# Six more scan inputs of a decoder layer on VectorE, without the spread by TensorE, in new orders

## The chip, the cores and the metric

The program runs on one core of a Trainium2 chip. The metric is the device time of one execution in microseconds (us). A core has TensorE (PE in the profile; PEld is its weight load), VectorE (DVE), ScalarE (ACT), GpSimd (POOL) and SyncE (SP), which here only issues DMAs. Each engine works through its own list of instructions in order and waits on semaphores where it needs another engine's result. SBUF is the on-chip memory with 128 partitions, PSUM the smaller one that TensorE writes into.

## The reference

One decoder layer over 16 sequences of 64 tokens with 128 features, in float32: a Mamba block, a cross attention and a gated feed-forward net, each followed by `x = layernorm(x + part(x))`. What matters here:

```
xz  = x @ W_in_o + b ; x_proj, z_proj = halves of xz       # 256 channels each
xm, zm = halves of x_proj @ W_in_i
xc  = silu(causal_conv4(xm)) ; dt, B, C = split(xc @ W_xp)  # 128, 16, 16
delta = softplus(dt @ W_dt + b_dt)
h_t = exp(delta_t * A) * h_(t-1) + (delta_t * xc_t) * B_t   # 256 channels x 16 states
y_t = sum over the 16 states of h_t * C_t, + D_skip * xc
out = ((y * silu(zm)) @ W_out_i * sigmoid(z_proj)) @ W_out_o + b
attention: l2-normed q, k; score = (q.k)^2; v = ctx @ Wv.T + bv; out = (score @ v) @ Wo.T + bo
ffn: silu(x@w1) * (x@w2), then gelu(@h1), gelu(@h2), @w3, with scales per column
```

## The kernel before, in words

Everything is held transposed, features on the partitions, tokens along the free dimension. The 1024 tokens are cut into 4 blocks of 256 tokens (4 sequences). A block goes through the Mamba part, then the attention, then the feed-forward net; the engines work on several blocks at once.

The recurrence has 256 channels times 16 states, that is 4096 rows, per token. A block's recurrence is cut into 8 **steps** (step s belongs to block s // 8, so there are 32). A step holds 128 partitions (16 states x 8 channels) by 1024 elements (4 groups of 8 channels x 256 tokens). For each step:

- `exponents` and `decay` make exp(delta * A) in PSUM. In block 0 TensorE spreads delta over the states and ScalarE takes the exponential; from step 8 on delta's rows are stored to HBM (`delta_store`) and come back replicated (`delta_fetch`, 512 KB each, ring of 3 buffers `delta_rep`), and ScalarE takes four exponentials of 128x252 (L1008).
- `scan_in` makes (delta * xc) * B in the step's slot of `state` (ring of 4 slots). In two ways. With a **spread**, TensorE writes the replicated rows of `du` = delta * xc into two PSUM banks (L707, 4 matmuls), and VectorE multiplies each with the B rows (L1171, two instructions of 128x512: one input in PSUM, one, `bc_rows`, in SBUF). Or by DMA: `du` is stored to HBM (`du_store`), fetched replicated (`du_fetch`, 512 KB, ring of 4 buffers `du_rep`), and GpSimd multiplies (L1323, one 128x1024). Steps 0 to 7, 12, 18 and 24 go the first way (`IN_ON_DVE`), the other 21 the second.
- `scan` is one instruction of VectorE (L1178) over the slot, in place.
- `scan_out` multiplies the state by the C rows on GpSimd (L1332) into `prod` (ring of 3).
- `mamba_sum` sums over the states on TensorE (L760) into a PSUM bank.

After the eighth sum of a block, VectorE adds the skip term and gates (`mamba_y`, L1209 and L1212), TensorE multiplies (`gate_out`, L771), and so on through `proj_out`, the norms (`norm_var` L787 on TensorE, `norm_scale` L1042 and L1044 on ScalarE, `norm_apply` on VectorE), `query`, `attend`, `attend_out`, `attn_out`, `gate_up` (L853), `hid1` and `hid2` (L867) and `down` (L881). `values` (L744 and L747) makes v: a matmul of `ones` with `bvT` puts the bias into the bank, two more add ctx @ Wv.T. For blocks 0 and 1 the residual is added by a matmul with the identity (L842 and in `down`), for (2, b) and (3, b) in `ADD_ON_DVE` by VectorE (`residual`, L1248). In that table the first number is the norm (2 attention, 3 feed-forward) and the second the block, so block 3's two are still added by TensorE.

What sets the order: `ORDER` holds one list of words per engine, written out (`kind:block` or `kind:step`), and each engine issues in that order. `HOME` says which of the 4 PSUM work banks each tile uses; a fill waits until the bank's tenant before it has been read. ScalarE's functions live in tables, and a function that is not in the loaded one costs a table load (L902), so the order decides how many there are: 35.

## Time and profile before

| | before |
|---|---|
| median of 3 runs | 220.98 us (220.96 to 222.82) |
| profiled execution | 222.47 us, of which the span is 220.7 us |
| TensorE busy | 197.7 us (90%) |
| GpSimd busy | 140.5 us (64%), nearly all between 20 and 159 us |
| ScalarE busy | 156.8 us (71%) |
| VectorE busy | 138.9 us (63%) |
| DMA moved | 33.9 MB |

The span is what the profiler records from the first to the last instruction; 1.8 us of the profiled execution lie around it, and that execution is 1.5 us above the median of the three runs. A share over the whole span misleads here: until about 160 us the recurrence runs beside everything else, after that only the attention and the feed-forward net of the last two blocks are left, almost all of it on TensorE.

### The profile page before, as it was taken

The numbers are of one execution on the slowest core, as the hardware profiler recorded it, in microseconds if no ns is written. First come the engines' busy times: TensorE is split into PE (matmuls) and PEld (weight loads), VectorE is DVE, ScalarE is ACT, GpSimd is POOL, SyncE is SP. The second block draws the span as 40 slices with busy tenths as digits, with TensorE's granted clock in tenths as the row PEclk, the third lists the DMA queues.
The fourth block names the chain that finished last, engine by engine and source line by source line (L and its number), as shares of the span: only waits on it lengthen the run. The fifth ranks groups of instructions, "written<-read, shape, count | busy, mean of one in ns | idle before, by whom it ended". The sixth has DMA issues, their size and how long they took to land.

```text
span 220.7 us, 4560 instructions
## 1 busy us (share of the span) xinstructions
PE 197.7 (90%) x1754; PEld 147.6 (67%) x1754; DVE 138.9 (63%) x180; ACT 156.8 (71%) x290; POOL 140.5 (64%) x74
## 2 busy tenths in 40 slices
PE   8899699879879597999999899999999969899991
PEld 6688457557545365787568667887577848688880
DVE  2888999899879957979666775927455300122001
ACT  4169845789999986899997988899628455631253
POOL 9902989899999999979999969997700000000000
PEclk9999999999999979999999999999999999999999
DMA  6995149999789589999879699930000000000001
GB/s 174 400 454 219 40 129 245 252 247 248 169 232 298 188 180 233 260 223 244 215 174 232 182 240 236 255 83 3 3 0 24 3 0 4 0 0 0 3 0 48
DMA packets 12057, 33.87 MB, mean 153 GB/s; under 512 B 1540, under 2 KB 4996, under 8 KB 11908
## 3 DMA queue, kind: packets, MB, share of 16 engines
q1 hardware_dynamic: 12036, 33.59, 56.9%
q8 instruction: 14, 0.23, 0.5%
q14 instruction: 7, 0.06, 0.1%
HBM read 31.12 MB, written 2.46 MB: 152 GB/s over the span
## 4 chain that ended last, share of the span: by engine, by line
PE 63%; ACT 11%; DVE 10%; POOL 6%; issue 4%; DMA 4%; SPq 0%; DVEq 0%; POOLq 0%; ACTq 0%
PE work L867 26%; POOL prod L1332 4%; DMA delta_rep<-delta_scratch 4%; PE work L760 4%; PE work L853 4%; PE work L707 3%; DVE state L1178 3%; PE work L816 3%; PE work L787 3%; PE work L832 3%; PE work L655 3%; ACT decay L1008 2%; ACT L902 2%; PE work L589 2%; PE work L771 2%
## 5 line engine op out<-in xcount | busy, mean ns | idle before, releaser
L1332 POOL TENSOR_TENSOR prod<-state,bc_rows 128x1024 f32<-128x1024 f32 x32 | 75.1, 2362 | 5.0 <-DVE state L1178 3.7
L1178 DVE TENSOR_TENSOR_SCAN state<-decay,state 128x1024 f32<-128x1024 f32 x32 | 72.1, 2277 | 3.3 <-POOL state L1323 2.9
L1323 POOL TENSOR_TENSOR state<-du_rep,bc_rows 128x1024 f32<-128x1024 f32 x21 | 49.4, 2363 | 3.2 <-DVE state L1178 2.2
L902 ACT ACT_TABLE_LOAD x35 | 44.9, 1283 | 1.3 <-PEq L1397 0.7
L1008 ACT ACTIVATE decay<-delta_rep,neg_a 128x252 f32<-128x252 f32 x96 | 39.5, 463 | 1.6 <-DVE state L1178 1.2
L867 PE MATMUL work<-hid_b,mat 128*128 128x256 f32 x128 | 28.8, 381 | 0.8 <-ACT mat L1066 0.8
L867 PE MATMUL work<-hid_a,mat 128*128 128x256 f32 x128 | 29.0, 381 | 0.1
L867 PEld LDWEIGHTS work<-hid_b,mat 128*128 128x128 f32 x128 | 24.1, 190 | 5.2 <-ACT mat L1066 1.2
L867 PEld LDWEIGHTS work<-hid_a,mat 128*128 128x128 f32 x128 | 24.1, 190 | 4.1 <-DVE hid_a L1280 0.5
L760 PE MATMUL work<-prod,mat 128*32 128x256 f32 x256 | 18.6, 387 | 0.8 <-ACT mat L1066 0.5
L1171 DVE TENSOR_TENSOR state<-work,bc_rows 128x512 f32<-128x512 f32 x22 | 14.0, 684 | 6.8 <-PE work L707 6.7
L853 PE MATMUL work<-x,mat 128*128 128x256 f32 x64 | 15.8, 388 | 0.8 <-DVE hid_a L1280 0.6
L853 PEld LDWEIGHTS work<-x,mat 128*128 128x128 f32 x64 | 11.6, 189 | 4.4 <-DVE hid_a L1280 2.0
L1233 DVE TENSOR_TENSOR final<-work,root_ffn 128x256 f32<-128x256 f32 x4 | 1.7, 425 | 18.6 <-ACT root_ffn L1044 18.6
L1082 ACT ACTIVATE hid_b<-work,vec 128x256 f32<-128x256 f32 x16 | 6.7, 470 | 8.0 <-PE work L867 7.8
L1272 DVE TENSOR_TENSOR mat<-work,rq 128x128 f32<-128x128 f32 x8 | 2.0, 286 | 16.2 <-PE work L832 16.2
L707 PE MATMUL work<-du,spread_one 64*128 64x256 f32 x88 | 11.9, 391 | 0.2 <-issue 0.2
L760 PEld LDWEIGHTS work<-prod,mat 128*32 128x32 f32 x256 | 6.0, 108 | 9.0 <-issue 5.1
L1013 ACT ACTIVATE decay<-decay 128x1008 f32<-128x1008 f32 x8 | 7.9, 995 | 5.4 <-PE decay L694 5.3
L1082 ACT ACTIVATE hid_a<-work,vec 128x256 f32<-128x256 f32 x16 | 6.7, 470 | 6.6 <-PE work L867 6.5
L655 PE MATMUL work<-xc,wxd 128*128 128x256 f32 x32 | 9.6, 452 | 1.7 <-ACT bc_small L990 1.5
L1280 DVE SCALAR_TENSOR_TENSOR hid_a<-up,work 128x512 f32<-128x512 f32 x8 | 5.5, 683 | 8.6 <-PE work L881 5.5
(128 smaller groups left out, 312.5 us busy)
## 6 DMA issues: line engine op xcount, KB each, us to landing
delta_rep<-delta_scratch SPq DMA_DIRECT2D x24, 512.0 KB, 7.5
du_rep<-du_scratch SPq DMA_DIRECT2D x21, 512.0 KB, 8.4
mat<-mats SPq DMA_DIRECT2D x1, 2560.0 KB, 13.2
du_scratch<-du SPq DMA_DIRECT2D x8, 128.0 KB
delta_scratch<-delta SPq DMA_DIRECT2D x6, 128.0 KB
bc_rows<-bc_scratch SPq DMA_DIRECT2D x6, 128.0 KB, 5.0
mat<-mats SPq DMA_DIRECT2D x1, 520.0 KB, 5.5
kv<-ctxT SPq DMA_DIRECT2D x1, 512.0 KB, 6.8
```

Of the source, the lines that this page charges most:

```text
L655: i = mm(tile(("dl", b))[:, c * T:(c + 1) * T], wxd[:, k, c * P:(c + 1) * P], xc[b % XC_KEEP][:, k, :], start=(k == 0), stop=(k == CH - 1))
L707: i = mm(tile(("r", s, h))[:, e * T:(e + 1) * T], spread_one[rows, e * ROUNDS + r, :, :].rearrange("p n i -> p (n i)"), du[b % KEEP][rows, ...
L760: i = mm(y[q * 32:(q + 1) * 32, c * T:(c + 1) * T], gather, prod[s % PROD_RING][:, q, :], start=(n == 0), stop=(n == STEPS - 1), skip_grou ...
L853: i = mm(tile((key, b, j))[:, n * T:(n + 1) * T], m(w)[:, (2 * j + n) * P:(2 * j + n + 1) * P], x2[b % 2][:, :], start=True, stop=True)
L867: i = mm(tile((key, b, j))[:, n * T:(n + 1) * T], w[:, k, c:c + P], src[:, k, :], start=(k == 0 and n == 0), stop=(k == FT - 1), skip_grou ...
L902: nc.scalar.preload_act_table_set(name)
L1008: i = act_(later(decay[:, s % DA_RING, q:q + 1, :]), later(delta_rep[k % DELTA_RING][:, q:q + 1, :]), ACT.Exp, scale=rate)
L1082: i = act_(dst[:, 2 * j + n, :], tile((key, b, j))[:, n * T:(n + 1) * T], ACT.Gelu, scale=scale[:, 2 * j + n:2 * j + n + 1])
L1171: i = vec_.tensor_tensor(slot(s)[:, HALVES * h:HALVES * (h + 1), :], tile(("r", s, h))[:, :].rearrange("p (e t) -> p e t", e=2), b_rows(b, ...
L1178: vec_.tensor_tensor_scan(h, decay[:, s % DA_RING, :, :].rearrange("p q t -> p (q t)"), h, 0.0, ALU.mult, ALU.add).then_inc(scanned, 1)
L1323: nc.gpsimd.tensor_tensor(slot(s), du_rep[k % DU_RING][:, :, :], b_rows(b, QUADS), ALU.mult).then_inc(in_ready, 1)
L1332: nc.gpsimd.tensor_tensor(prod[s % PROD_RING][:, :, :], slot(s), bc_rows[b % KEEP][:, 1, None, :].broadcast_to([P, QUADS, T]), ALU.mult).t ...
```

## The change

Steps 10, 13, 16, 19, 23 and 27 get their scan input on VectorE from rows replicated by DMA: one instruction of 128x1024 whose two inputs, `du_rep` and `bc_rows`, are both in SBUF. The steps that used a spread after block 0 (12, 18, 24) go to GpSimd, so GpSimd makes 18 instead of 21 and TensorE spreads only for block 0. `du_fetch` runs for 24 steps instead of 21, in the same ring of 4, and `du_store` of block 0 goes. The bias of the values of blocks 1 to 3 is added by VectorE in PSUM instead of by a matmul, block 3's two residuals move to VectorE, the bias matmul of block 0 uses the identity. All five orders and the bank table are new.

```diff
-IN_ON_DVE = (0, 1, 2, 3, 4, 5, 6, 7, 12, 18, 24)
+IN_ON_DVE = (0, 1, 2, 3, 4, 5, 6, 7, 10, 13, 16, 19, 23, 27)
+IN_BY_SPREAD = (0, 1, 2, 3, 4, 5, 6, 7)
-ADD_ON_DVE = ((2, 0), (2, 1), (2, 2), (3, 0), (3, 1), (3, 2))
+BIAS_ON_DVE = (1, 2, 3)
+ADD_ON_DVE = ((2, 0), (2, 1), (2, 2), (3, 0), (3, 1), (3, 2), (2, 3), (3, 3))
...
     "act": """
-        decay:30 decay:31 query:2 hid2:1:0 hid2:1:1 attend:2:0 attend:2:1 query_norm:2 norm_var:2:2
+        decay:29 attend:2:0 decay:30 decay:31 hid2:1:0 hid2:1:1 attend:2:1 query_norm:2 norm_var:2:2
...
             def du_fetch(s):
                 b, n = divmod(s, STEPS)
-                k = len(on_pool(0, s))
+                k = len(fetched(0, s))
                 wait_du_stored(sp, b, n // ROUNDS)
                 if k >= DU_RING:
-                    sp.wait_ge(in_ready, k - DU_RING + 1)
+                    wait_scan_in(sp, fetched(0, s)[k - DU_RING])
...
             def values(b):        # TensorE
                 wait_bank_free(pe, ("v", b))
-                mm(tile(("v", b))[:, 0:TILES * P].rearrange("p (t n) -> p t n", t=TILES), ones,
-                   m("bvT")[:, None, :].broadcast_to([P, TILES, P]), start=True, stop=False, skip_group_check=True)
+                alone = b in BIAS_ON_DVE
+                if not alone:
+                    mm(tile(("v", b))[:, 0:TILES * P].rearrange("p (t n) -> p t n", t=TILES), ident,
+                       m("bvT")[:, None, :].broadcast_to([P, TILES, P]), start=True, stop=False, skip_group_check=True)
...
             def scan_in(s):       # VectorE
                 if s >= RING:
                     dve.wait_ge(product, s - RING + 1)
+                if s not in IN_BY_SPREAD:
+                    k = len(fetched(0, s))
+                    dve.wait_ge(du_loaded[k % DU_RING], 16 * (k // DU_RING + 1))
+                    vec_.tensor_tensor(slot(s), du_rep[k % DU_RING][:, :, :], b_rows(b, QUADS), ALU.mult).then_inc(in_ready_dve, 1)
+                    return
...
             def values(b):        # VectorE
                 wait_filled(dve, ("v", b))
+                if b in BIAS_ON_DVE:
+                    both = tile(("v", b))[:, 0:TILES * P].rearrange("p (t n) -> p t n", t=TILES)
+                    vec_.tensor_tensor(both, both, m("bvT")[:, None, :].broadcast_to([P, TILES, P]), ALU.add).then_inc(biased, 1)
+                    dve.wait_ge(biased, BIAS_ON_DVE.index(b) + 1)
                 dve.wait_ge(rk_ready, b + 1)
```

What the new orders do at three places. First VectorE, from scan 14 of block 1 to the end of `mamba_y:1` (line numbers of the new kernel are some 30 higher). Before:

```order
L1178 SCALAR_TENSOR_TENSOR state<-decay,state 128x1024 x2
L1171 TENSOR_TENSOR state<-work,bc_rows 128x512 x2
L1272 TENSOR_TENSOR mat<-work,rq 128x2x64 x2
L1209 SCALAR_TENSOR_TENSOR work<-xc,vec,work 128x256 x2
L1212 TENSOR_TENSOR yg<-work,mgate 128x512
L1248 TENSOR_TENSOR work<-work,x 128x256
```

Now, from scan 15 on:

```order
L1207 SCALAR_TENSOR_TENSOR state<-decay,state 128x1024
L1281 TENSOR_TENSOR work<-work,x 128x256
L1196 TENSOR_TENSOR state<-du_rep,bc_rows 128x1024
L1212 TENSOR_SCALAR ssk<-work 128x32
L1215 RECIPROCAL rk<-ssk 128x32
L1221 TENSOR_TENSOR work<-work,mat 128x256
L1232 TENSOR_TENSOR vmask<-work,rk 128x16x8 x2
L1275 SCALAR_TENSOR_TENSOR x_0<-work,b_centred,root_attn 128x256
L1242 SCALAR_TENSOR_TENSOR work<-xc,vec,work 128x256 x2
L1245 TENSOR_TENSOR yg<-work,mgate 128x512
```

The scan input of step 18 by spread (L1171, the work bank) is gone, that of step 16 from `du_rep` (L1196) stands in its place, and `key_norm:1`, the bias (L1221) and block 0's second norm come ahead of `mamba_y:1`.

Second GpSimd, from scan output 13 to the scan outputs of block 2 (steps 13 to 18). Before:

```order
L1332 TENSOR_TENSOR prod<-state,bc_rows 128x1024 x3
L1323 TENSOR_TENSOR state<-du_rep,bc_rows 128x1024 x3
L491 TENSOR_TENSOR du<-delta,xc 128x256
L1332 TENSOR_TENSOR prod<-state,bc_rows 128x1024
L1323 TENSOR_TENSOR state<-du_rep,bc_rows 128x1024
L1332 TENSOR_TENSOR prod<-state,bc_rows 128x1024 x2
```

Now:

```order
L1365 TENSOR_TENSOR prod<-state,bc_rows 128x1024 x4
L513 TENSOR_TENSOR du<-delta,xc 128x256
L1356 TENSOR_TENSOR state<-du_rep,bc_rows 128x1024 x2
L513 TENSOR_TENSOR du<-delta,xc 128x256
L1365 TENSOR_TENSOR prod<-state,bc_rows 128x1024 x2
L1356 TENSOR_TENSOR state<-du_rep,bc_rows 128x1024 x2
```

GpSimd makes two scan inputs (17, 18) ahead of scan output 16 instead of three, and both `du` of block 3 stand early.

Third ScalarE in the last part, from block 3's scores (before) or `hid2:2:0` (now) to the gate of its feed-forward net (`up`). Before:

```order
L1066 ACTIVATE attn_rest<-work 128x512 x2
L902 ACT_TABLE_LOAD
L1057 ACTIVATE rq<-work,vec 128x256
L1059 ACTIVATE rq<-rq 128x256
L1033 ACTIVATE sq_attn<-work,b_centred 128x256
L1042 ACTIVATE root_attn<-work,vec 128x256
L1044 ACTIVATE root_attn<-root_attn 128x256
L902 ACT_TABLE_LOAD
L1082 ACTIVATE hid_a<-work,vec 128x256 x4
L1073 ACTIVATE up<-work 128x512 x2
```

Now:

```order
L1106 ACTIVATE hid_a<-work,vec 128x256 x2
L926 ACT_TABLE_LOAD
L1081 ACTIVATE rq<-work,vec 128x256
L1083 ACTIVATE rq<-rq 128x256
L926 ACT_TABLE_LOAD
L1106 ACTIVATE hid_a<-work,vec 128x256 x2
L1057 ACTIVATE sq_attn<-work,b_centred 128x256
L926 ACT_TABLE_LOAD
L1066 ACTIVATE root_attn<-work,vec 128x256
L1068 ACTIVATE root_attn<-root_attn 128x256
L926 ACT_TABLE_LOAD
L1097 ACTIVATE up<-work 128x512 x2
```

Four table loads stand where two stood; the whole list has 39 instead of 35, two of the four added ones ahead of the end of the recurrence and two behind it.

## Rows read from the trace of the kernel before

**Rows 1.** The page, busy time of each engine over the span.

```profile
PE 197.7 (90%) x1754; PEld 147.6 (67%) x1754; DVE 138.9 (63%) x180; ACT 156.8 (71%) x290; POOL 140.5 (64%) x74
```

**Rows 2.** Busy time by stretch; the first row names the columns.

```profile
core 0: us, PE busy (x) PEld busy (x) DVE busy (x) ACT busy (x) POOL busy (x), PEclk, DMA share, GB/s
20.00:161.00 141.00, 127.87 (x1274) 90.52 (x1271) 113.17 (x123) 118.59 (x226) 129.88 (x61) 0.99 0.76 189
...
33.00:148.00 115.00, 104.19 (x945) 74.65 (x942) 92.71 (x104) 99.83 (x196) 109.03 (x50) 0.99 0.90 223
50.00:85.00 35.00, 29.92 (x356) 19.41 (x355) 28.92 (x39) 32.65 (x67) 34.65 (x17) 0.95 0.85 220
85.00:124.00 39.00, 36.53 (x356) 26.83 (x354) 30.28 (x31) 34.13 (x68) 36.69 (x18) 1.00 0.93 225
```

**Rows 3.** The page, costliest groups: us busy, mean ns, idle before and its releaser.

```profile
L1332 POOL TENSOR_TENSOR prod<-state,bc_rows 128x1024 f32<-128x1024 f32 x32 | 75.1, 2362 | 5.0 <-DVE state L1178 3.7
L1178 DVE TENSOR_TENSOR_SCAN state<-decay,state 128x1024 f32<-128x1024 f32 x32 | 72.1, 2277 | 3.3 <-POOL state L1323 2.9
L1323 POOL TENSOR_TENSOR state<-du_rep,bc_rows 128x1024 f32<-128x1024 f32 x21 | 49.4, 2363 | 3.2 <-DVE state L1178 2.2
L902 ACT ACT_TABLE_LOAD x35 | 44.9, 1283 | 1.3 <-PEq L1397 0.7
L1008 ACT ACTIVATE decay<-delta_rep,neg_a 128x252 f32<-128x252 f32 x96 | 39.5, 463 | 1.6 <-DVE state L1178 1.2
...
L1171 DVE TENSOR_TENSOR state<-work,bc_rows 128x512 f32<-128x512 f32 x22 | 14.0, 684 | 6.8 <-PE work L707 6.7
...
L1248 DVE TENSOR_TENSOR work<-work,x 128x256 f32<-128x256 f32 x6 | 2.6, 426 | 0.7 <-PE work L881 0.7
```

**Rows 4.** Timeline of VectorE: start us, us, what, idle before it and its releaser.

```profile
49.21 2.28 DVE L1178 TENSOR_TENSOR_SCAN state<-decay,state 128x1024 f32<-128x1024 f32 x1
...
57.13 1.29 DVE L1171 TENSOR_TENSOR state<-work,bc_rows 128x512 f32<-128x512 f32 x2 [0.84 <-PE work L707]
...
81.47 1.29 DVE L1171 TENSOR_TENSOR state<-work,bc_rows 128x512 f32<-128x512 f32 x2 [2.71 <-PE work L707]
...
85.41 0.69 DVE L1212 TENSOR_TENSOR yg<-work,mgate 128x512 f32<-128x512 f32 x1
...
108.25 1.29 DVE L1171 TENSOR_TENSOR state<-work,bc_rows 128x512 f32<-128x512 f32 x2 [0.92 <-PE work L707]
```

**Rows 5.** The chain that ended last, pieces: start us, us, what.

```profile
12.50 1.99 PE work L655 x8
...
33.69 0.86 PE work L707 x8
...
76.67 3.61 PE work L655 x8
...
129.31 0.86 PE work L780 x4
...
156.57 0.44 PE work L747 x4
...
159.44 0.61 PE work L760 x8
...
213.64 1.28 ACT L902
```

**Rows 6.** Timeline, first microseconds: GpSimd, and VectorE's line L1124 in short (ns min/median/max).

```profile
5.79 2.08 POOL L1305 TENSOR_TENSOR spread_a<-vec,neg_a 128x1024 f32<-128x1024 f32 x1 [0.26 <-DVE neg_a L1116]
7.80 0.62 POOL L1314 COPY wbc<-mat 128x512 f32<-128x512 f32 x1
...
6.96 1.54 DVE L1124 SCALAR_TENSOR_TENSOR conv_start<-taps_in,bf,vec 128x64 f32<-128x64 f32 x2
...
L1124 DVE SCALAR_TENSOR_TENSOR conv_start<-taps_in,bf,vec x2: 626/806/987, 7.0 to 7.9; 128x64 f32<-128x64 f32 x2
```

**Rows 7.** Lines L491 and L1323 in short: ns min/median/max, first and last start.

```profile
L491 DVE TENSOR_TENSOR du<-delta,xc x2: 424/424/425, 15.0 to 15.4; 128x256 f32<-128x256 f32 x2
...
L1323 POOL TENSOR_TENSOR state<-du_rep,bc_rows x21: 2345/2360/2392, 37.4 to 148.2; 128x1024 f32<-128x1024 f32 x21
...
DMA to landing us min/median/max: 4.9/8.4/13.1
```

**Rows 8.** Timeline: GpSimd's last outputs of blocks 1 and 3, SP's last fetch.

```profile
74.64 6.98 POOL L1332 TENSOR_TENSOR prod<-state,bc_rows 128x1024 f32<-128x1024 f32 x3
...
154.17 4.69 POOL L1332 TENSOR_TENSOR prod<-state,bc_rows 128x1024 f32<-128x1024 f32 x2 [1.30 <-PE work L760]
...
139.93 0.77 SPq L533 DMA_DIRECT2D du_rep<-du_scratch  x1
```

**Rows 9.** Timeline of ScalarE behind its last table load.

```profile
214.94 0.47 ACT L1042 ACTIVATE root_ffn<-work,vec 128x256 f32<-128x256 f32 x1
```

More of the change, by code:

```diff
@@ L227, in emptied_in @@
     if kind == "scan_in":
-        return [("r", at[0], h) for h in range(HALVES)]
+        return [("r", at[0], h) for h in range(HALVES)] if at[0] in IN_BY_SPREAD else []
     one = {"conv": "xm", "query": "q", "query_norm": "ssq", "key_norm": "ssk", "values": "v", "gate_out": "oi"}
@@ L398, in wait_du_stored @@
         def wait_du_stored(eng, b, c):
-            eng.wait_ge(du_stored[b % KEEP, c], 16 * (b // KEEP + 1))
+            eng.wait_ge(du_stored[b % KEEP, c], 16 * len([o for o in range(b % KEEP, b + 1, KEEP) if stores_du(o, c)]))
         def wait_bank_free(eng, key):
@@ L413, in on_dve, with spread_by_pe, fetched, stores_du @@
             return [s for s in range(first, last) if s in IN_ON_DVE]
+        def spread_by_pe(first, last):
+            return [s for s in range(first, last) if s in IN_BY_SPREAD]
+        def fetched(first, last):
+            return [s for s in range(first, last) if s not in IN_BY_SPREAD]
+        def stores_du(b, c):
+            return len(fetched(STEPS * b + ROUNDS * c, STEPS * b + ROUNDS * (c + 1))) > 0
         def by_dma(first, last):
@@ L421, in by_pe, with fetched_for_dve @@
             return [s for s in range(first, last) if s not in DELTA_BY_DMA]
+        def fetched_for_dve(first, last):
+            return [s for s in fetched(first, last) if s in IN_ON_DVE]
         def stores_delta(b, c):
```

172 lines of the change are left out of this document (88 added, 84 removed).

## The prediction

> **What bounds the kernel now.** I read the busy times first: TensorE 197.7 us of 220.7, everything else under 157 [rows 1]. That says TensorE, but it is an average over two parts. The chain shows the seam: the last sum over the states ends at 159.44 + 0.61 = 160.05 us [rows 5], and the 60.7 us behind it are nearly all TensorE. In the first part, from 20 to 161 us, the busy times are GpSimd 129.9, TensorE 127.9, ScalarE 118.6 and VectorE 113.2 of 141 us [rows 2]. The costliest groups say what GpSimd does: 32 outputs and 21 scan inputs of 2.36 us each [rows 3]; what idle time it has comes from waits for a scan (3.7 and 2.2 us). So in the first part a ring runs: scan input, scan on VectorE (2.28 us), output on GpSimd, sum on TensorE, with no engine much below 80%. A gain on one engine passes on only as far as the other three let it. The DMA queues are no idle reserve either: from 33 to 148 us their share is 0.90, between 85 and 124 us 0.93 [rows 2].
>
> **The profiled execution** took 222.47 us, span 220.7. The sum below is against it. It lies 1.49 us above the median of 220.98. Part of that may be a stretch in which TensorE ran slow: eight matmul records of L655 took 3.61 us at 76.67 and 1.99 us at 12.50, and the granted clock from 50 to 85 us is 0.95 [rows 2, 5]. That is 1.6 us; I take it as belonging to this execution and carry the 1.49 us over to the median.
>
> **The change, part by part.**
>
> TensorE. It loses three spreads of 0.86 us (2.6), three bias matmuls and two identity matmuls of 0.43 us each (half of the 0.86 us of two like matmuls): 2.15 [rows 5]. Together 4.7 us, of which 2.6 + 1.3 = 3.9 come ahead of the last sum. The two 128-column matmuls of values:3 (0.44 us, rows 5) move behind it, so 4.3 us leave the first part and the second gets 0.44 and loses one identity matmul of 0.43. The other identity matmul, block 3's in `down`, stands while ScalarE still works on its input; I count nothing for it. What replaces it, an addition of 0.43 us on VectorE, runs beside the last table load of 1.28 us [rows 3, 5]; without that load it would cost 0.5 us at the very end.
>
> GpSimd. Three scan inputs less: 3 x 2.36 = 7.1 us. This is the largest term, if nothing takes it back.
>
> VectorE. It loses three pairs of 1.29 us and the waits for the spreads ahead of them, 0.84, 2.71 and 0.92 us: 3.9 + 4.5 = 8.4 us [rows 4]. It gets six multiplications of 128x1024. No row shows one. 256 elements take 426 ns and 512 take 684 [rows 3], so 1.01 ns an element, and 1024 take 1.20 us: 7.2 us for six. Two bias additions (256 elements, 0.43 us) fall in the first part. By this, VectorE comes out 0.3 us lighter.
>
> But the six are of a kind that VectorE hardly runs now: **both inputs in SBUF**, while GpSimd, which reads SBUF as well, is busy nine tenths of the time. What does the trace have of that kind? Two instructions at the start, L1124, with only 64 elements. The first ran from 6.96 for 987 ns, to 7.95, and GpSimd's instruction beside it ended at 5.79 + 2.08 = 7.87. The second took 626 ns, to 8.50, and GpSimd's next ended at 7.80 + 0.62 = 8.42 [rows 6]. Both end 0.08 us after GpSimd's. With GpSimd idle, `du`, also with two inputs in SBUF and four times the elements, took 424 ns [rows 7]. So such an instruction appears to wait until GpSimd's current one is through. By that a VectorE scan input waits between 0 and 2.36 us; met at a random point, 1.18 us. And if the two take turns, GpSimd's next instruction waits for VectorE's: between 0 (no row shows it) and 1.20 us. I take 1.18 and 1.20, since the ends at +0.08 us, twice, are what turns look like, and all 21 of GpSimd's inputs now lie between 2345 and 2392 ns [rows 7], as they would where nothing of that kind runs beside them. Then GpSimd pays 6 x 1.20 = 7.2 us for the 7.1 it saves: **its gain is gone**. VectorE pays 6 x 1.18 = 7.1 us more.
>
> The Trainium skill says this outright (SBUF — State Buffer, "Who interferes with whom"): a DVE instruction with two SBUF inputs contends with a GpSimd one that reads SBUF, and the second to issue blocks fully until the first is done. The trace agrees on VectorE's side with its two ends 0.08 us behind GpSimd's; on GpSimd's side no row here shows it.
>
> How this passes through the ring. Block 1: now VectorE takes from scan 8 at 49.21 to the end of `mamba_y:1` at 85.41 + 0.69 = 86.10, 36.9 us [rows 4]. It gets three new inputs (10, 13, 16) of 2.38 and one bias of 0.43, +7.6; it loses two pairs (2.6) and two waits (0.84 + 2.71): +1.4. Scan 17 then follows directly. Against that the last output of block 0 comes about a microsecond earlier, GpSimd making one input less before it. I take block 1 as even, 0. Blocks 2 and 3: GpSimd takes from 81.62 to 158.86 [rows 8]; it has 12 inputs instead of 14 (-4.7) and is held up three times, by 19, 23 and 27 (+3.6): -1.1. TensorE's relief lets it skip part of its 1.30 us wait for a sum [rows 8]: -0.6. The last sum moves by -1.7 us. VectorE's +2.4 for each further input finds idle time there (30.3 busy of 39 us, rows 2).
>
> ScalarE. 39 table loads instead of 35. Each is 1.28 us [rows 3], and the next function starts 0.02 us behind it [rows 5, 9], so 4 x 1.28 = 5.1 us, 2.6 of it in the first part, where 22 us are idle. I count nothing for these, with 34.1 of 39 us busy between 85 and 124 the cover is thin. The two behind stand around block 3's norm, where `down:2` (1.7 us) is moved in as cover; I take 0.3 us. The Trainium skill (ScalarE: Activation LUTs, "What ACT_TABLE_LOAD costs") gives a load and a drain, about 2.66 us a switch, by which the four would cost 10.6 us. The trace does not agree: the gap on the far side is 0.02 us.
>
> DMA. Three more fetches of 512 KB; at 223 GB/s for a share of 0.90 each takes 2.1 us of the queues, 6.3 us. `du_store:0` goes, early, outside the crowded stretch. The last fetch is issued at 139.93 and with the median of 8.4 us lands near 148 [rows 7, 8]. With the ring no faster than by 2 us the queues would be some 0.96 busy. I count nothing for it; it caps the gain.
>
> Sum: -1.7 + 0.3 (loads behind) + 0.44 - 0.43 = **-1.4 us**: 221.1 profiled, 219.6 us median.
>
> **The rivals.**
>
> *No collision.* VectorE and GpSimd do not hold each other up, as they do not in 21 of 21 inputs now. Then GpSimd keeps 7.1 us and TensorE's 4.3 us become the limit: -4.3 and the tail +0.3, 218.5 profiled, 217.0 median; with shorter waits (TensorE idles 13 of 141 us) down to 214. Against it stand the two ends of L1124.
>
> *DMA sets the pace.* 103.5 us of share now (0.90 x 115) and 6.3 more at the highest sustained share, 0.93, fill 118 us instead of 115: the last landing moves by +3. Now 12 us lie between it and the last sum, while decay (four of 463 ns), scan, output and sum need some 1.9 + 2.3 + 2.4 + 0.6 = 7 [rows 3, 5], so 5 of slack take it up: between -2 and +0, 220.5 median. It decides when the ring would otherwise gain more than 2 us; it does not turn the sign.
>
> *VectorE becomes the bound, slower.* Step 23's input waits for the product that GpSimd has just finished (ring of 4 slots), exactly when GpSimd starts its next instruction, so it waits a whole 2.36 us. If GpSimd, always ready, gets in first each time, all six do: 6 x 1.18 = 7.1 more on VectorE, with scans queued behind. Half of it exposed is 3.5: +2.1, and with the added loads holding up decays +1.5 more: 223 to 225, 224 median. It decides once more than about 3 us of that is exposed; VectorE would be at some 127 of 141 us.
>
> **How the numbers follow.** What a measurement here can tell from no change is about 1%, 2.2 us. Chances: the forecast 0.55, no collision 0.22, DMA 0.08, VectorE the bound 0.15. The forecast's own range is 217.5 to 221.5, about a third of it below 218.8. Faster: 0.55 x 0.35 + 0.22 x 0.9 + 0.01 = 0.40. Slower: 0.15 x 0.75 + 0.55 x 0.08 + 0.01 = 0.17. Same: 0.43. The range leaves out the far end of no collision and of the slower case: 215.5 to 223.5.
>
> **What would show it.** GpSimd's outputs and inputs with a maximum of about 3.5 us instead of 2.39, six or so of them, and the new VectorE inputs at 1.2 to 3.6 us, mean near 2.4: the collision. All at 2.36 and 1.20: none, and the time should be 217 or less. The waits for L707 at steps 12, 18, 24 gone. 39 loads of 1.28 us. The last sum near 158.4. The forecast is wrong if GpSimd has more idle time than now while VectorE has none (the third rival), or if decays wait for `delta_rep`, which they now hardly do.

## The result: 7.4% slower

The changed kernel takes 238.84 us (median of 4 runs, 237.72 to 243.81) against 221.9 us for the kernel before (4 runs beside it, 220.96 to 222.94): a ratio of 1.074, 95% interval 1.069 to 1.079. The forecast was 219.6 us, the range 215.5 to 223.5. Both were wrong, and so was the sign. A run more than 1.5% above the fastest of its kernel counts as slow (here the one at 243.81) and stays out of the ratio. The profiled execution after took 237.72 us, span 235.9.

### The profile after

The page of the changed kernel: busy time of each engine, then PEclk, the granted clock of TensorE in 40 slices of 5.9 us.

```profile
PE 199.6 (85%) x1720; PEld 147.5 (63%) x1720; DVE 150.1 (64%) x185; ACT 161.8 (69%) x294; POOL 139.2 (59%) x71
...
PEclk9999999999995589999975899999999999999998
```

TensorE ran 34 matmuls fewer than in [rows 1] and was busy 1.9 us longer: its granted clock was 0.5 in the two slices from 71 to 83 us, and 0.7, 0.5 and 0.8 in the three from 118 to 136 us. The first of these stretches begins some 6 us ahead of the first stop described below, so not all of the low clock is an effect of the stops. GpSimd lost only 1.3 us, not 7.1.

Where the time went: the last sum over the states ends at 173.86 + 1.07 = 174.93 us, against 160.05 [rows 5]. That is 14.9 of the 15.2 us; the 61.0 us behind it are those of before. Busy time by stretch:

```profile
20.00:161.00 141.00, 118.26 (x1027) 82.23 (x1025) 114.43 (x116) 110.77 (x208) 118.65 (x54) 0.92 0.77 198
```

Against the same stretch before [rows 2] every engine but VectorE is less busy: TensorE 118 for 128 us, GpSimd 119 for 130, ScalarE 111 for 119. So no engine became the bound. All of them wait. For whom, the waits say (engine and line that wait, what they wait for: us in total, times, longest):

```profile
DVE mat L1305 <- PE work L856: 16.1, 3, 8.0
...
POOL prod L1365 <- DVE state L1207: 11.3, 7, 5.3
...
PEld work L856 <- issue: 10.3, 5, 6.5
POOL prod L1365 <- PE work L784: 9.5, 4, 5.0
...
ACT zgate L992 <- PE work L668: 9.0, 1, 9.0
PE work L856 <- issue: 9.0, 3, 6.3
```

L856 is `attend_out`, 128 matmuls of 64x64, each with its weight load. "Issue" is time in which an engine waited for nothing that the profile shows. TensorE stopped there three times for 9.0 us, in the middle of a loop with no semaphore in it. The second stop, in the timeline of TensorE (start, us, what, idle before):

```profile
120.47 0.37 PE L856 MATMUL work<-mat,vmask 64*32 64x64 f32 x4
120.55 0.31 PE L856 MATMUL work<-attn_rest,vmask 64*32 64x64 f32 x1
127.16 0.43 PE L856 MATMUL work<-attn_rest,vmask 64*32 64x64 f32 x6 [6.31 <-issue]
```

Six matmuls of this stage were still to come. VectorE, which takes instructions in order, had `attend_out:1` as its next and waited 8.01 us for them, with scan 24 behind it:

```profile
113.11 6.60 DVE L1207 TENSOR_TENSOR_SCAN state<-decay,state 128x1024 f32<-128x1024 f32 x3
127.72 0.49 DVE L1305 TENSOR_TENSOR mat<-work,rq 128x128 f32<-128x128 f32 x2 [8.01 <-PE work L856]
```

In the kernel before none of the four `attend_out` stages has a stop; each takes 1.3 to 1.4 us from its first matmul's start to its last one's.

Beside this, the predicted collision is there too. VectorE's new inputs and GpSimd's two kinds of multiplication, busy us and mean ns:

```profile
L1365 POOL TENSOR_TENSOR prod<-state,bc_rows 128x1024 f32<-128x1024 f32 x32 | 77.7, 2444 | 21.0 <-DVE state L1207 11.3 <-PE work L784 9.5
L1356 POOL TENSOR_TENSOR state<-du_rep,bc_rows 128x1024 f32<-128x1024 f32 x18 | 45.0, 2516 | 1.9 <-issue 1.8 <-POOL prod L1365 0.2
L1196 DVE TENSOR_TENSOR state<-du_rep,bc_rows 128x1024 f32<-128x1024 f32 x6 | 13.1, 2178 | 0.5 <-POOL prod L1365 0.5
```

The one input that met an idle GpSimd (84.99 us) took 1.22 us, the one that started just behind a GpSimd instruction (109.35 us) 3.36, a whole instruction more. GpSimd's means were 2362 and 2363 ns [rows 3]: 32 x 82 + 18 x 153 ns = 5.4 us more, 0.9 per input.

### The profile page after: what moved, and what is told of

Its sections match the earlier page's. It is cut to its first block, busy times and chain, and to the rows that moved or that the text cites. A ratio compares the mean times of both kernels' runs of the same rounds, so it can differ in the third digit from the quotient of the medians.

```text
span 235.9 us, 4496 instructions
## 1 busy us (share of the span) xinstructions
PE 199.6 (85%) x1720; PEld 147.5 (63%) x1720; DVE 150.1 (64%) x185; ACT 161.8 (69%) x294; POOL 139.2 (59%) x71
## 4 chain that ended last, share of the span: by engine, by line
PE 54%; DVE 20%; issue 10%; ACT 8%; POOL 4%; DMA 3%; DVEq 0%; POOLq 0%; ACTq 0%; SPq 0%
PE work L891 13%; PE work L877 5%; DVE state L1207 5%; POOL prod L1365 4%; DVE xc L1172 4%; DVE state L1196 4%; PE work L856 3%; PE work L795 3%; PE work L784 3%; DMA delta_rep<-delta_scratch 3%; PE work L840 3%; PE work L729 3%; PE decay L716 3%; PE work L677 3%; PE work L905 2%
## 5 line engine op out<-in xcount | busy, mean ns | idle before, releaser
L1365 POOL TENSOR_TENSOR prod<-state,bc_rows 128x1024 f32<-128x1024 f32 x32 | 77.7, 2444 | 21.0 <-DVE state L1207 11.3
L926 ACT ACT_TABLE_LOAD x39 | 50.0, 1283 | 1.4 <-PEq L1430 0.7
L1356 POOL TENSOR_TENSOR state<-du_rep,bc_rows 128x1024 f32<-128x1024 f32 x18 | 45.0, 2516 | 1.9 <-issue 1.8
L784 PE MATMUL work<-prod,mat 128*32 128x256 f32 x256 | 19.3, 407 | 3.8 <-POOL prod L1365 2.7
L1281 DVE TENSOR_TENSOR work<-work,x 128x256 f32<-128x256 f32 x8 | 3.4, 430 | 22.9 <-PE work L905 15.0
L856 PE MATMUL work<-attn_rest,vmask 64*32 64x64 f32 x256 | 7.9, 268 | 9.0 <-issue 9.0
L877 PE MATMUL work<-x,mat 128*128 128x256 f32 x64 | 15.1, 385 | 0.3 <-issue 0.3
L1196 DVE TENSOR_TENSOR state<-du_rep,bc_rows 128x1024 f32<-128x1024 f32 x6 | 13.1, 2178 | 0.5 <-POOL prod L1365 0.5
L840 PE MATMUL work<-qmask,keys 32*64 32x256 f32 x128 | 9.4, 447 | 4.6 <-DVE qmask L1287 1.5
L856 PEld LDWEIGHTS work<-attn_rest,vmask 64*32 64x32 f32 x256 | 6.2, 123 | 9.6 <-issue 9.6
L1200 DVE TENSOR_TENSOR state<-work,bc_rows 128x512 f32<-128x512 f32 x16 | 10.1, 678 | 2.1 <-PE work L729 2.1
```

Source lines behind the costliest of these rows:

```text
L784: i = mm(y[q * 32:(q + 1) * 32, c * T:(c + 1) * T], gather, prod[s % PROD_RING][:, q, :], start=(n == 0), stop=(n == STEPS - 1), skip_grou ...
L840: i = mm(tile(("s", b, g))[e * SEQ:(e + 1) * SEQ, p * HI * SEQ:(p + 1) * HI * SEQ], keysT[b % KV_KEEP][r, t:t + SEQ], qmask[r, :, t:t + SE ...
L856: i = mm(tile(("o", b, e))[32 * g:32 * g + 32, p * SEQ:(p + 1) * SEQ], vmask[b % KV_KEEP][r, p, g, 32 * i_:32 * i_ + 32], attn[g][r, p, i_ ...
L877: i = mm(tile((key, b, j))[:, n * T:(n + 1) * T], m(w)[:, (2 * j + n) * P:(2 * j + n + 1) * P], x2[b % 2][:, :], start=True, stop=True)
L926: nc.scalar.preload_act_table_set(name)
L1196: vec_.tensor_tensor(slot(s), du_rep[k % DU_RING][:, :, :], b_rows(b, QUADS), ALU.mult).then_inc(in_ready_dve, 1)
```

## What stops TensorE: counting instructions

TensorE's program has 3597 instructions in the changed kernel, and the trace has a DMA queue of kind "instruction", q8, with 14 packets of 16 KB: 256 instructions a packet. (A program of 3835 instructions, below, had 15.) So the program comes in by DMA while it runs. I counted the matmul records up to each stop and looked up where that matmul stands in the program's list of instructions. This was done for all kernels below as well; here are the stops found, with those of the experiments. The last column has the start of q8's packet nearest to the stop and the time at which TensorE goes on:

| kernel | stage | begins at instruction | stops behind instruction | less 1221 | packet, goes on (us) |
|---|---|---|---|---|---|
| after | attend_out:0 | 979 | 1221 | 0 | 76.45, 79.34 |
| after | attend_out:1 | 1744 | 1988 | 3 x 256 - 1 | 124.33, 127.16 |
| after | attend_out:2 | 2506 | 2756 | 6 x 256 - 1 | 171.00, 173.63 |
| e6_before_small | attend_out:0 | 1223 | 1477 | 256 | 88.89, 91.46 |
| e10_six_on_gpsimd | attend_out:0 | 1087 | 1221 | 0 | 82.64, 85.63 |
| e11_before_late_edge | attend_out:2 | 2760 | 3012 | 7 x 256 - 1 | 159.11, 161.52 |
| e2_before_shift | sum 31, right behind attend_out:2 | 2741 | 3013 | 7 x 256 | 174.42, 176.91 |

(e3 stops where after does, e4 at the last two of after's.) Every stop, in both programs and at five different shifts of them, falls on the same place in every 256 instructions; I call that place the edge of a piece. And each one, those of e3 and e4 included, ends 2.3 to 3.0 us behind the start of a packet, whether the stop was 0.5 or 6.8 us long. That ties the end of the stops to the packet, as the place ties their begin to the piece. `attend_out` is 256 instructions in 1.3 us, the densest code of the kernel. In the changed kernel the first three begin 14, 11 and 5 instructions behind an edge, so the stage eats nearly a whole piece at that pace. In the kernel before, the edge falls into the middle of each stage, and the other half of the piece is slower code.

How late the next piece is depends on the DMA queues. q8's packet for the second stop does not appear from 118 to 124 us, and does between 124 and 125 (queue: packets, MB, share of 16 engines; first the six microseconds, then the one):

```profile
q1 hardware_dynamic: 493, 1.46, 103.7%
...
q1 hardware_dynamic: 61, 0.22, 93.3%
q8 instruction: 1, 0.02, 7.9%
```

Its record runs from 124.33 to 125.58 us, and TensorE goes on at 127.16; the edge ahead of the stage was passed near 118.2. What stood in front of the packet is in the timeline of the queue that SyncE feeds: six fetches of 512 KB between 111.3 and 118.6 us, each some 2 us of all queues, and a store.

```profile
111.27 2.90 SPq L569 DMA_DIRECT2D delta_rep<-delta_scratch  x2
114.26 1.19 SPq L555 DMA_DIRECT2D du_rep<-du_scratch  x2
115.51 0.56 SPq L560 DMA_DIRECT2D delta_scratch<-delta  x1
117.47 0.52 SPq L569 DMA_DIRECT2D delta_rep<-delta_scratch  x1
118.08 0.55 SPq L555 DMA_DIRECT2D du_rep<-du_scratch  x1
```

At the third stop the queues are empty (the share from 170 to 174 us is 0.02): edge near 169.7 us, stage from 170.37, packet 171.00 to 172.31, on at 173.63. So from the edge to going on there are 3.9 us here, with idle queues, and 9.0 at the second stop, and the stage has 1.3 us of work to cover it. The 3.9 us are no constant: at the same third stop, also at a share of 0.01, they are 4.3 us in e4 (stop 2.24 us) and 2.6 in e3 (0.51), and 2.3 in e11. What decides when the packet starts is thus only in part the place of TensorE, and stays open.

If this is the cause, moving the edges alone must move the loss.

## The experiments

Ratios are to the kernel before, run on the same chip.

### e1, e2: shift the edges by waits

Both kernels get more instructions at TensorE's start, 108 in the changed one, 145 in the kernel before:

```diff
                 for n in range(WARM_UP):
                     mm(bank[WORK_BANKS - 1][:, 0:T], mid[:, 0:P], mid[:, :], start=True, stop=True)
+                    for _ in range(SHIFT * (n + 1) // WARM_UP - SHIFT * n // WARM_UP):
+                        pe.wait_ge(zeroed, 1)
```

> The changed kernel with 108 more instructions of 64 bytes in TensorE's stream, all at its start: waits that are already met, put between the 18 warm-up matmuls. Nothing else differs. TensorE's program is 3597 such instructions and the instruction queue brings it in pieces of 16 KB, 256 instructions. In the changed kernel the first three attend_out stages begin at instruction 979, 1744 and 2506, that is at 211, 208 and 202 of a piece, and all three stop 3 to 7 matmuls before their end; that is one instruction in the piece each time, near 194. With 108 more they begin at 63, 60 and 54, so that the edge falls near their middle, as in the kernel before (115, 64, 36). Theory A (refills): the stops of 0.85, 6.31 and 1.81 us go to under 0.3 each, the slow clock behind them too, and the time falls from 238 to 225 to 230 us. Theory B (the collisions of VectorE's six inputs with GpSimd are what costs): the stops may move but the time stays at 236 to 239. Theory C (the new orders are slow by themselves): 238, the stops stay where they are.

Measured: 234.28 us, ratio 1.053 (1.045 to 1.062). All stops are gone. But the waits were not hidden: they lengthened the warm-up, and the first product began at 13.08 us, not 4.92. The span of 231.1 less these 8.2 us is 222.9, 13 us under the 235.9 of after: an estimate of what the place of the edge is worth, if the late start passes through in full. The expected 225 to 230 was missed by the price of the probe.

> The kernel before with 145 more such instructions at TensorE's start (waits already met, between the warm-up matmuls). Its four attend_out stages begin at 115, 64, 36 and 76 of a piece of 256 instructions; now at 4, 209, 181 and 221. Theory A (refills): the second and third attend_out now stop near their end for 1 to 6 us each as the changed kernel's do, the fourth (no transfers beside it) for under 2, and the time rises from 221 to 225 to 233 us. Theories B and C: no stop, 221 us, at most 0.5 more for the added waits.

Measured: 244.58 us, ratio 1.105 (1.097 to 1.114), well above the expected 225 to 233. The profiled run is the fastest of the four, 240.6 us; the others lie from 244.41 to 246.99. Of the 18.0 us between its span and that of before, 12.2 us are the late start (17.09 us instead of 4.91), 3.5 more are there by the first `attend_out`. Of the three expected stops one came, 1.22 us at 176.91, just behind the third stage and the 16 instructions of sum 31, at instruction 3013: the edge again. The second stage did not stop. Two large pieces of `hid2` stand ahead of it, and q8's packet came at 133.9 us, before the stage began at 135.9: I had looked at where the edge lay, not at how long TensorE takes from it to the stage. With so much of the time in the probe itself, the run settles little and was repeated more cleanly.

### e5, e6, e9: shift the edges by small matmuls

One-column matmuls take 27 ns a pair with their weight load and replace a part of the warm-up:

```diff
+                for n in range(SMALL):
+                    mm(bank[WORK_BANKS - 1][0:1, 0:1], mid[:, 0:1], mid[:, 0:1], start=True, stop=True)
...
-WARM_UP = 18
+WARM_UP = 10
+SMALL = 62
```

> The shift of 108 instructions again, for the changed kernel, without the 8.2 us that the added waits took at the start (the first matmul behind the warm-up began at 13.08 us there, not 4.92). Now 8 of the 18 warm-up matmuls are gone and 62 matmuls of one column and one row stand in their place: 108 instructions more, attend_out:0 to 2 begin at 63, 60 and 54 of a piece of 256. Theory A (refills): no stop in any attend_out, the first matmul behind the warm-up within 2 us of 4.92, and the 13 us that the first shift had gained behind its late start (235.9 against 231.1 less 8.2) show in the time: 222 to 227 us against 238. Theory B (collision) or C (orders): 234 to 239.

Measured: 229.5 us, ratio 1.034 (1.026 to 1.042), 9.3 us under after. No stop in any `attend_out`. The time is 2.5 us above the expected range, and the shortened warm-up is one reason: four matmuls of the first product took 2.07 us instead of the 1.26 of after, and the first scan starts 3.0 us later:

```profile
21.72 2.28 DVE L1207 TENSOR_TENSOR_SCAN state<-decay,state 128x1024 f32<-128x1024 f32 x1
```

(after)

```profile
24.75 2.28 DVE L1210 TENSOR_TENSOR_SCAN state<-decay,state 128x1024 f32<-128x1024 f32 x1
```

(e5.) So the 9.3 us are a lower estimate of what the stops were worth. The granted clock was low from 74 to 81 and from 115 to 122 us, and once more at 187 to 190.

> The kernel before with 84 more instructions at TensorE's start by the same small matmuls (50 of them for 8 warm-up matmuls). Its first attend_out now begins at 199 of a piece of 256 instructions, some ten behind the edge near 190 where the changed kernel's stops lie, with only small sums ahead of it; the other three begin at 148, 120 and 160, so that the edge comes in their first third. Theory A (refills): the first attend_out stops near its end for 1 to 6 us with the transfers beside it, the others hardly; the time rises from 222 to 224 to 229 us. Theories B and C: nothing stops, 221 to 223 us.

Measured: 235.1 us, ratio 1.056 (1.046 to 1.067), more than expected. **This is the deciding run**: the old kernel, its orders, transfers and arithmetic untouched, gets a stop of the new kernel's kind and size, and most of its loss, from 84 instructions at its start. The shortened warm-up alone does not do it: e11 below shortens it further, and its first `attend_out` has no stop. The timeline of TensorE:

```profile
84.37 0.25 PE L835 MATMUL work<-attn_rest,vmask 64*32 64x64 f32 x3
91.46 0.31 PE L835 MATMUL work<-attn_rest,vmask 64*32 64x64 f32 x1 [6.84 <-issue]
91.70 1.08 PE L763 MATMUL work<-prod,mat 128*32 128x256 f32 x8
92.71 2.08 PE L641 MATMUL work<-x,wfz 128*128 128x256 f32 x4
```

It stopped 6.84 us with one matmul of the stage left, while the ring transfers filled the queues (share 1.04 from 85 to 88.5 us), and what came behind ran at half the clock: four matmuls in 2.08 us instead of 1.03. The span is 232.1, 11.4 more than before: 6.8 for the stop, 0.9 for the start (the stage begins at 83.15 instead of 82.27 us); the other 3.7 come behind it, where the granted clock from 87 to 101 us is 0.51, and 1.00 in the kernel before.

> The changed kernel with the same 108 instructions more, but the small matmuls stand ahead of the warm-up ones, and 12 of these are left instead of 10. In the run with the small ones last, the clock was low behind them: the four matmuls of the first product took 2.07 us, not 1.26, and its chain stood 1 to 1.5 us later. If that was the clock, they take 1.0 to 1.3 us here, the stops in attend_out stay away, and the time is 1 to 1.5 us under that run: 228 us. If the low clock at the start cost nothing in the end, 229.5.

Measured: 227.32 us, ratio 1.014 (1.007 to 1.021). The cure failed: the four matmuls still took 1.91 us, and the first scan starts at 24.74 us, as in e5. That the clock is the reason fits the rows all the same: the four matmuls of L645, a product of weights, took 1.82 us at 10.32 us, the same four 1.03 us in after at 7.77 (L642), nearly a factor of two. (The granted clock reads 1.00 there in both, but the trace's record of it begins only at 11.9 us here and at 5.4 us in after.) All four runs (224.41 to 228.26) lie under those of e5 (228.62 to 231.79), which ran on another chip; the profiled ones, 228.26 and 228.64, do not show why.

### e11: the old kernel with the edge ahead of its third stage

The same edit with 92 small matmuls and 8 warm-up ones.

> The kernel before with 164 more instructions at TensorE's start (92 small matmuls for 10 warm-up ones). Its attend_outs begin at 23, 228, 200 and 240 of a piece of 256. The third, at about 158 us, has the edge some ten instructions before it and small sums ahead, with a DMA share under 0.2: the refill theory says that it stops for about 1.8 us, as the changed kernel's third did, and not for 6.8 as the first one of this kernel did under full queues. The second and the fourth have the edge 38 and 50 instructions before them; ahead of the second stand large matmuls, so at most 1 us. Time 224 to 227 us, 1 us of it from the shorter warm-up. If the stops depended on something else than the place of the edge and the queues, the first would still stop, or none.

Measured: 228.15 us, ratio 1.025 (1.020 to 1.030); span 224.7. The third `attend_out` is the one that stops, two matmuls before its end, and the others do not, as expected; the stop is only 0.48 us, not 1.8. The packet's record began at 159.11, ahead of the stage (159.58), where in after it began 0.63 us behind its start; TensorE went on 2.4 us after the packet began, as in after (2.6). So the stop is what is left of the refill when the piece runs out; why the packet started 1.1 us earlier here, with both edges a few instructions ahead of the stage, stays open. Of the 4.0 us of span above the kernel before, 1.6 are there when the third stage begins (159.58 for 157.95 us); most of the other 2.4 is the stretch from 180 to 190 us, which ran at a lower clock (sixteen matmuls of `hid2` in 5.39 us for 3.62).

### e4: fewer bytes in the queues

```diff
+                n = QUADS * T // (1 if k < DU_RING else 4)
-                sp.dma_start(du_rep[k % DU_RING][:, :, :].rearrange("p q t -> p (q t)"), rows).then_inc(du_loaded[k % DU_RING], 16)
+                sp.dma_start(du_rep[k % DU_RING][:, :, :].rearrange("p q t -> p (q t)")[:, 0:n], rows[:, :, 0:n]).then_inc(du_loaded[k % DU_RING], 16)
```

and the same for delta.

> The changed kernel with the replicated fetches of delta and of du cut to a quarter of their 512 KB from the second use of each buffer on (three quarters of these rows are stale: that part of the data is left out). Orders and instructions are the same, so the refills fall on the same instructions. Theory A: the stop in the second attend_out shrinks from 6.3 us to the 1 to 2 us that the third one takes with no transfers beside it, since the refill's packets no longer stand behind a full queue; the first stays at 0.8 to 1.8, the third at 1.8; the time falls by 5 to 9 us, to 229 to 233. If the stop has nothing to do with the DMA queues (a mere semaphore or clock effect) it stays at 6.3 us. If the transfers themselves set the pace (theory D), the time falls by more than the stop: waits for delta and du rows go, and the time is under 226.

Measured: 232.11 us, ratio 1.035 (1.027 to 1.043). Stops of 0, 2.66 and 2.24 us for 0.85, 6.31 and 1.81, at the same instructions:

```profile
116.13 0.22 PE L858 MATMUL work<-attn_rest,vmask 64*32 64x64 f32 x1
119.00 0.31 PE L858 MATMUL work<-attn_rest,vmask 64*32 64x64 f32 x6 [2.66 <-issue]
```

The position is set by the program, the length by what stands in the queues. With three quarters of the replicated bytes gone the kernel is still 3.5% slower than before, and not under the 226 us of theory D, so the transfers are not what sets the pace as a whole. They are worth more than the stops alone, though: the span is 8.7 us under that of after, the stops are 4.1 us shorter, and the mean granted clock is 0.966 instead of 0.945. How the other 4.6 us divide between the clock and the transfers is not shown.

### e3, e7: take the collision away

```diff
-                    vec_.tensor_tensor(slot(s), du_rep[k % DU_RING][:, :, :], b_rows(b, QUADS), ALU.mult).then_inc(in_ready_dve, 1)
+                    if s in (10, 13, 19):
+                        dve.wait_ge(decay_ready, {10: 9, 13: 13, 19: 19}[s])
+                        other = decay[:, 0, 0, :]
+                    else:
+                        key = {16: ("ssk", 1), 23: ("ssk", 2), 27: ("q", 2)}[s]
...
+                    vec_.tensor_tensor(slot(s), du_rep[k % DU_RING][:, :, :], other[:, None, :].broadcast_to([P, QUADS, T]), ALU.mult).then_inc(in_ready_dve, 1)
```

> The changed kernel, but the six inputs on VectorE multiply the replicated rows by values that lie in PSUM instead of the B rows in SBUF (the B rows are left out of these six steps). Orders and transfers are the same. Theory B (collision): the six take about 1.2 us each (13.1 -> 7.2 us of VectorE) and GpSimd's multiplies go back to 2345 ns (6 us of GpSimd); if that is the cause of the loss, the time falls to 221 to 226 us. Theory A (refills): the collisions cost at most their own 6 us and mostly beside other waits; attend_out still stops for about 0.9, 6 and 1.8 us and the time stays at 233 to 238 us.

Measured: 235.51 us, ratio 1.058 (1.050 to 1.066), 3.3 us under after. VectorE's six took 1192 (three with `decay`) and 1208 ns (three with a work bank) in the mean, GpSimd's 2358 and 2359: the collision was gone entirely. The stops stayed, and the first even grew to 3.32 us (the second 6.74, the third 0.51). As the refill theory expected.

> Both at once: the changed kernel with the 108 instructions of small matmuls at the start, and the six inputs on VectorE multiplied by values in PSUM (the B rows are left out of these six). Theory A with the collision as the smaller part: the 3.3 us that the collision was worth under the stops (235.5 against 238.8) come off again, so 219 to 223 us, level with the kernel before or 1 to 3 us under it. If the collision was hidden behind the stops it is worth more now: 216 to 219. If it only counted through the stops it is worth nothing: the time of the run with the small matmuls alone.

This kernel has the edits of e5 and e3 together. Measured: 221.75 us (10 runs), ratio 0.997 (0.993 to 1.001): level with the kernel before. Both costs removed, the loss is gone. And this run still carries the late start of e5: its first scan begins at 24.74 us, that of the kernel before at 21.14. If those 3.6 us pass through, the changed kernel without both costs would stand near 218 us, which is an estimate and was not run. That leaves no sign of a third loss of size, such as the new orders. Without the stops the collision is worth 229.5 - 221.75 = 7.7 us, not 3.3. Part of that is clock: from 161.6 to 191.6 us, where no input is made, e5 has 0.94 and e7's like stretch 1.00 with the same work, 30.0 against 28.2 us:

```profile
161.60:191.60 30.00, 27.77 (x281) 21.98 (x280) 9.87 (x19) 14.96 (x26) 1.54 (x1) 0.94 0.02 6
```

(e5's row; columns as in [rows 2].)

```profile
156.20:184.40 28.20, 25.98 (x277) 20.80 (x276) 9.88 (x19) 14.90 (x26) 1.47 (x1) 1.00 0.02 6
```

(e7's row.) In the stretches with inputs, e7 stands 2.0 us ahead at the first `attend_out` and gains 0.6 and 2.9 us up to the third: 5.5 us, and 1.7 more for the clock behind. The 5.5 us are not the collision's waits alone: e5's clock was low from 115 to 122 us, and e7's was not. Nor does anything here split them further.

### e10: the six inputs on GpSimd instead

```diff
-IN_ON_DVE = (0, 1, 2, 3, 4, 5, 6, 7, 10, 13, 16, 19, 23, 27)
+IN_ON_DVE = (0, 1, 2, 3, 4, 5, 6, 7)
```

with the six steps moved from VectorE's list into GpSimd's, and the start of e9.

> The kernel of the run with the small matmuls first, and the six scan inputs on GpSimd, each behind a step of GpSimd's list at which its buffer is free, with the same fetches: VectorE loses 6 x 2.18 us, GpSimd gains 6 x 2.36 and loses the 1.0 us that each collision took, +8 us, so it has 147 us of work in its 160. No collision is left. If VectorE's collisions cost by holding VectorE (scans and what follows them), the time falls by 2 to 6 us, to 222 to 226; if they cost by holding GpSimd, whose products the sums wait for, it rises by 2 to 6 us, to 230 to 234. I take the first: 225.

Measured: 233.39 us median, where I expected 225. The four runs lie too far apart (228.71, 233.11, 233.67 and 234.18 us) for a ratio; the profiled one took 233.67, and I read it for the place of a stop alone. The first `attend_out` stopped for 4.92 us although it has the harmless place of e9: the edge lies 134 instructions behind its begin. In e5 the packet of that piece came at 68.70 us, with TensorE 52 matmuls ahead of the stage. Here TensorE stood at the same matmul near 70.8, but the packet's record runs from 82.64 to 84.09, behind a burst in SyncE's queue:

```profile
72.97 1.86 SPq L556 DMA_DIRECT2D du_rep<-du_scratch  x3
76.23 3.06 SPq L570 DMA_DIRECT2D delta_rep<-delta_scratch  x2
79.39 0.55 SPq L556 DMA_DIRECT2D du_rep<-du_scratch  x1
```

So a shift protects only as long as no such burst stands ahead of the packet. The question whether GpSimd or VectorE should make the six is not answered by this run.

### e8: the other part of the change alone

```diff
+BIAS_ON_DVE = (1, 2, 3)
-ADD_ON_DVE = ((2, 0), (2, 1), (2, 2), (3, 0), (3, 1), (3, 2))
+ADD_ON_DVE = ((2, 0), (2, 1), (2, 2), (3, 0), (3, 1), (3, 2), (2, 3), (3, 3))
```

on the kernel before.

> The kernel before with the change's other part alone: the values' bias of blocks 1 to 3 added on VectorE, and the residuals (2,3) and (3,3) too, right behind the steps that they follow in the changed kernel; orders, transfers and scan inputs as before. TensorE loses 20 instructions, so the attend_outs begin at 111, 56, 24 and 64 of a piece (115, 64, 36, 76 before): no stop. My prediction counted 1.5 us less of TensorE and about 1.7 us more of VectorE: 220 to 223 us. If this part carries a loss of its own it is in the tail: 224 or more.

Measured: 223.45 us (10 runs), ratio 1.009 (1.005 to 1.013), just above the expected 220 to 223, and on the side of a loss. The last `attend_out` starts at 184.27 instead of 185.86 us, 1.6 earlier, and the tail gives more than that back. The lead is not a gain of the edit: it is there at the first `attend_out` already (80.50 for 82.27), since the eight matmuls that took 3.61 us in the kernel before [rows 5] took 1.97 here. The three bias matmuls less show no gain at all. TensorE before (L867 is `hid2`):

```profile
187.28 0.70 PE L842 MATMUL work<-x,mat 128*128 128x256 f32 x2
188.01 0.70 PE L845 MATMUL work<-mat,wouto_wo_c 128*128 128x256 f32 x2
189.37 0.67 PE L787 MATMUL work<-sq_attn,mat 128*128 128x256 f32 x2 [0.66 <-ACT sq_attn L1033]
189.88 3.62 PE L867 MATMUL work<-hid_b,mat 128*128 128x256 f32 x16
```

and in e8:

```profile
186.46 0.67 PE L849 MATMUL work<-mat,wouto_wo_c 128*128 128x256 f32 x2 [0.71 <-issue]
188.25 0.67 PE L791 MATMUL work<-sq_attn,mat 128*128 128x256 f32 x2 [1.12 <-ACT sq_attn L1037]
188.76 5.30 PE L871 MATMUL work<-hid_b,mat 128*128 128x256 f32 x16
```

The identity matmul (L842) ran while TensorE would have waited anyway. Without it TensorE idles 0.71 and then 1.12 us, where it idled 0.66, and the sixteen matmuls behind take 5.30 us instead of 3.62: the granted clock from 187 to 199 us is 0.86, it was 1.00. So the stretch without the 0.43 us matmul is 1.7 us longer. That the longer idle time brought the clock down is argued from this one pair of profiles; in the ten runs of e8 the mean granted clock never exceeds 0.991, while the kernel before reaches 1.00 in some. In the changed kernel `hid2:2:0` is moved ahead of this place, and no slow stretch is seen there.

### e12: the scan inputs' part in the old orders

Steps 12, 18 and 24 on VectorE from fetched rows, in the order of before.

> The kernel before, its orders and bias kept, with the inputs of steps 12, 18 and 24, which VectorE makes from spreads, made on VectorE from rows replicated by DMA instead (three spreads less, three fetches more, the two stores of block 0 that nobody reads left out), and 23 small matmuls for 3 warm-up ones, so that the attend_outs begin at 119, 50, 22 and 62 of a piece as before. Collision theory: each of the three takes 1.2 to 3.4 us in place of 2 x 0.69 and adds about 1 us to GpSimd, which is 93% busy here from 20 to 140 us; TensorE's 3 x 1.0 us count little: 222 to 226 us. If DMA-made inputs are as good as the spreads, 220 to 222.

Measured: 233.14 us, ratio 1.046 (1.040 to 1.051), above the expected range. The three inputs took 2735 ns in the mean, and that is the smaller part. Most of the loss lies between the first and the second `attend_out`, 85 to 132 us, 8.7 us more than before, and there is no stop. Timeline of VectorE:

```profile
108.16 2.28 DVE L1211 TENSOR_TENSOR_SCAN state<-decay,state 128x1024 f32<-128x1024 f32 x1
114.23 2.61 DVE L1200 TENSOR_TENSOR state<-du_rep,bc_rows 128x1024 f32<-128x1024 f32 x1 [3.79 <-DMA bc_rows<-bc_scratch]
119.14 2.29 DVE L1211 TENSOR_TENSOR_SCAN state<-decay,state 128x1024 f32<-128x1024 f32 x1 [2.30 <-ACT decay L1036]
```

Step 24's input stands two scans ahead of its use, as the spread's did, and waits for block 3's B and C rows with scan 22 behind it. TensorE's granted clock was low as well, 0.57 from 116 to 128 us. How the 8.7 us divide is not shown. This kernel says nothing clean on the price of the collision; it does say that fetched rows do not fit the old orders as they stand.

## Why the prediction was wrong, point by point

**TensorE, -4.7 us.** The matmuls went as counted (1720 for 1754). What failed is the step's premise, that TensorE's time is the sum of its instructions' durations and of waits that the profile names. Its instructions themselves have to arrive. The stops are 9.0 us, and 9.3 us of time went with them (after against e5, which starts 3.0 us later). The forecast had no term for it and none of the rivals had it; the sum's largest error is this missing term. It could have been read: the page lists q8, and an `attend_out` of 256 instructions in 1.4 us stood in the trace of before.

**GpSimd's gain is gone; the collision.** Mechanism right, sizes near: VectorE's input 2.18 us in the mean (2.38 predicted), 0.9 us on GpSimd for each (1.20 predicted), and the stated signs came: a longest GpSimd instruction of 3.35 us (3.5 predicted), VectorE's between 1.2 and 3.4. The trace agrees with the rule of the Trainium skill that the prediction cited (SBUF — State Buffer, "Who interferes with whom"), now on both sides: the instruction that came second waited for the whole of the first.

**How it passes through the ring: even, then -1.7.** The step that failed beside the missing term. Forecast and "no collision" were 2.6 us apart; e5 and e7 are 7.7 apart, some 5.5 up to the third `attend_out`. I credited VectorE's idle time as cover. But VectorE works in order, and a scan behind an input that took 3.4 us is late for the sum, for TensorE and for the next output, however idle the engine is on average. That way of passing on is argued; the runs show its size.

**Table loads and tail, +0.3.** As forecast: 39 loads of 1283 ns, the next function 0.01 us behind (228.91 + 1.28, then 230.20), the tail 61.0 us for 60.7. In e8 the tail lost 1.7 us at a lower clock, just where the identity matmul is gone that I had counted as a gain of 0.43 us.

**DMA, nothing.** The share between 20 and 161 us is 0.77, as before (0.76), and e4 shows that the bytes do not set the pace as a whole. But their burstiness sets how long a stop lasts: 6.3 us or 2.7.

**The rivals.** The slower one named the right moment (step 23's input, 3.36 us) but a wrong bound: VectorE is not busy, it waits. "No collision" at 217: e7 is that case without the stops, at 221.75, but with a first scan 3.6 us later than in the kernel before. Less that start it would be near 218 (an estimate), so this rival's sum for the ring was about right.

## What to carry to other kernels

Count instructions, not only microseconds: where TensorE runs a few hundred tiny matmuls in a row, look at the packets of its instruction queue and at where they fall, since any edit ahead of that place, even one that removes work, moves them. Before a change is judged, shift the program by half a piece and time it again; a difference that a shift can make is not the change's. Thinning the transfers around a dense stage shortens the stop (6.31 to 2.66 us in e4). Splitting the stage by slower work should help too, but was not run. And a matmul that fills a wait may not be free to remove: see what the clock does behind the gap.

## What the runs showed of the hardware that I had not expected

- TensorE's instructions come in 16 KB packets of 256 by a queue that shares the DMA engines with data. From the edge to going on 2.3 to 4.3 us with idle queues (e11, e3, after, e4), 9.0 us behind six fetches; from the packet's start to going on 2.3 to 3.0 us at every stop. Once a packet came at 82.64 us that had come at 68.70 in a like kernel.
- All stops found lie at instruction 1221 + 256 k, give or take one, in both programs and at all shifts.
- An instruction that only holds met waits, put between warm-up matmuls, costs TensorE 76 to 84 ns (8.2 us for 108, 12.2 us for 145), a pair of one-column weight load and matmul 27 ns.
- Of two 128x1024 multiplications with two inputs in SBUF, one on VectorE and one on GpSimd, the later waits for the whole of the earlier: 1.22 us alone, up to 3.36 us. With one input in PSUM, 1.16 to 1.22 us and GpSimd at 2358 ns.
- Behind idle times of 0.71 and 1.12 us sixteen matmuls took 5.30 us instead of 3.62 (granted clock 0.86 instead of 1.00), in one pair of profiles.
